# Routed tiles counted in halves: 19 tiles of 256 rows and 4 of 128 in place of 23 of 256

**Trace summary.** One profiled execution on the slowest core, in us unless ns is written; L12 is line 12 of the kernel. 1 busy time (PEld: TensorE's weight loads), 2 busy tenths in 40 slices (PEclk: granted clock), 3 DMA queues, 4 the chain that ended last, 5 costly groups with the idle time before them and its releaser, 6 DMA issues.

```text
span 964.4 us, 16076 instructions
## 1 busy us (share of the span) xinstructions
PE 913.5 (95%) x6037; PEld 829.5 (86%) x6037; DVE 534.6 (55%) x929; ACT 490.0 (51%) x797; POOL 234.5 (24%) x135
## 2 busy tenths in 40 slices
PE   6999998999999999999999999982999999999995
PEld 3778776888888888889999999981899999999995
DVE  4754446322232234225467667655677777777772
ACT  4533234322242223225455555532788888888882
POOL 2010003030010000001112333323144444444443
PEclk9799999899999999999999999995899999999998
DMA  7210003979223002004455655404788888888873
GB/s 252 63 54 1 1 1 125 267 177 268 63 88 130 0 1 88 0 0 137 151 165 182 197 176 183 135 34 158 230 231 234 235 229 233 232 230 230 232 177 33
DMA packets 55552, 135.60 MB, mean 141 GB/s; under 512 B 8680, under 2 KB 25832, under 8 KB 55502
## 3 DMA queue, kind: packets, MB, share of 16 engines
q1 hardware_dynamic: 43150, 107.48, 36.6%
q0 software_dynamic: 12352, 27.43, 12.8%
HBM read 105.10 MB, written 29.79 MB: 140 GB/s over the span
## 4 chain that ended last, share of the span: by engine, by line
PE 90%; DVE 4%; DMA 2%; ACT 2%; issue 1%; POOL 0%; POOLq 0%; SPq 0%; DVEq 0%; ACTq 0%
PE bank L1145 28%; PE bank L1147 27%; PE bank L1146 27%; PE bank L1509 1%; PE bank L1446 1%; PE bank L1184 1%; DMA routed_x<-rows,small 1%; PE bank L1274 1%; PE bank L1355 1%; DMA big<-routed_x 1%; PE bank L1192 1%; PE bank L1212 1%; PE bank L1427 1%; DVE big L862 0%; DMA big<-in_xT 0%
## 5 line engine op out<-in xcount | busy, mean ns | idle before, releaser
L1145 PE MATMUL bank<-act_hi,w_hi 128*128 128x256 f32 (+2 forms) x912 | 293.6, 322 | 3.2 <-DVE act_lo L983 1.4
L1147 PE MATMUL bank<-act_hi,w_lo 128*128 128x256 f32 (+2 forms) x912 | 287.2, 315 | 0.0
L1146 PE MATMUL bank<-act_lo,w_hi 128*128 128x256 f32 (+2 forms) x912 | 287.1, 315 | 0.0
L624 DVE SCALAR_TENSOR_TENSOR h_lo<-bank,h_hi 128x512 fp32r<-128x512 f32 x192 | 132.3, 691 | 275.5 <-ACT h_hi L368 275.4
L368 ACT ACTIVATE h_hi<-bank 128x512 fp32r<-128x512 f32 x192 | 114.5, 598 | 328.4 <-PE bank L1147 267.4
L1145 PEld LDWEIGHTS bank<-act_hi,w_hi 128*128 128x128 f32 x912 | 175.3, 192 | 15.9 <-DVE act_lo L983 1.8
L1146 PEld LDWEIGHTS bank<-act_lo,w_hi 128*128 128x128 f32 x912 | 175.6, 193 | 10.1
L1147 PEld LDWEIGHTS bank<-act_hi,w_lo 128*128 128x128 f32 x912 | 175.2, 192 | 10.5
L1145 PE MATMUL bank<-h_hi,w_hi 128*128 128x512 f32 (+1 forms) x512 | 179.3, 350 | 2.7 <-DVE h_lo L624 2.7
L1146 PE MATMUL bank<-h_lo,w_hi 128*128 128x512 f32 (+1 forms) x512 | 172.9, 338 | 0.0
L1147 PE MATMUL bank<-h_hi,w_lo 128*128 128x512 f32 (+1 forms) x512 | 172.8, 337 | 0.0
(11 more groups left out here) (161 smaller groups left out, 946.9 us busy)
## 6 DMA issues: line engine op xcount, KB each, us to landing
raw<-in_w_moe SPq DMA_DIRECT2D x92, 512.0 KB, 4.8
raw<-in_w_ex SPq DMA_DIRECT2D x64, 512.0 KB, 4.0
routed_x<-rows POOLq DMA_DIRECT2D x2, 8385.0 KB, 43.3
raw<-in_w_sh SPq DMA_DIRECT2D x12, 512.0 KB, 4.1
big<-routed_x SPq DMA_DIRECT2D x23, 258.0 KB, 3.9
big<-in_moe_b SPq DMA_DIRECT2D x23, 128.0 KB, 5.4
big<-in_cond_w SPq DMA_DIRECT2D x8, 260.0 KB, 4.0
big<-in_xT SPq DMA_DIRECT2D x4, 512.0 KB, 5.0
```

Of the source, the lines that this page charges most:

```text
L624: dve.scalar_tensor_tensor(h_lo[:, u % RING, :], bank[u % RING][:, :], 0.0, h_hi[:, u % RING, :].bitcast(F32), ALU.max, ALU.subtract).then ...
L1145: pe.matmul(out, a_hi, b_hi, start=start, stop=False, skip_group_check=True)
L1146: pe.matmul(out, a_hi, b_lo, start=False, stop=False, skip_group_check=True)
L1147: return pe.matmul(out, a_lo, b_hi, start=False, stop=stop, skip_group_check=True)
```

**Timings so far.**

| what | value |
|---|---|
| median of 3 runs | 967.81 us (966.89 to 969.48) |
| the profiled execution, its own time | 966.21 us |
| its span | 964.4 us |
| TensorE busy | 913.5 us (95%) |
| VectorE busy | 534.6 us (55%) |
| ScalarE busy | 490.0 us (51%) |
| GpSimd busy | 234.5 us (24%) |
| TensorE in the chain that ended last | 90% |

**Computes.**

```python
logits = jnp.einsum('bsh,eh->bse', x, Wr)
probs = jax.nn.softmax(logits, axis=-1)
top_v, top_i = jax.lax.top_k(probs, K)              # K = 2, E = 8
top_v = top_v / jnp.sum(top_v, axis=-1, keepdims=True)
for e in range(E):
    w_e = jnp.sum(jnp.where(top_i == e, top_v, 0.0), axis=-1)
    h = jnp.einsum('bsh,mh->bsm', x, W1[e]) + b1[e]     # 256 -> 1024
    h = jax.nn.gelu(h, approximate=False)
    y = jnp.einsum('bsm,hm->bsh', h, W2[e]) + b2[e]     # 1024 -> 256
    out = out + y * w_e[..., None]
```

**Modification.** The number of tiles stays 23. The last four have 128 rows, and each takes the last odd half of an expert's rows; the other 19 have 256. The table is worked out in two parts, one for each kind of tile. In a short tile the up products still run over 256 columns, while activations, splits, transposes, down products, results and scatter-adds are halved. The rows of a short tile are asked for, and the wait for their buffer stands, ahead of the four quarters of its weights.

```diff
-TILES = (TOKENS * CHOICES + EXPERTS2 * (TILE - 1)) // TILE
+SINGLES = 4
+HALF_TILES = (TOKENS * CHOICES + EXPERTS2 * (P - 1)) // P
+PAIRS = max((HALF_TILES - odd) // 2 + max(0, odd - SINGLES) for odd in range(EXPERTS2 + 1))
+TILES = PAIRS + SINGLES
...
-            def load_tile(t, at, t_before):
+            def load_tile(t, at, t_before, n=SUBS):
...
+                if n < SUBS:
+                    sp.wait_ge(added[at % 2], 16 * SUBS * t_before)
+                    load_tokens(sp, t, at, n)
                 quarter(0)
                 quarter(1)
-                if t_before is not None:
+                if n == SUBS and t_before is not None:
                     sp.wait_ge(added[at % 2], 16 * SUBS * t_before)
-                if at > 1 or t_before is not None:
+                if n == SUBS and (at > 1 or t_before is not None):
                     load_tokens(sp, t, at)
                 quarter(2)
                 quarter(3)
...
-            with sp.Fori(1, (TILES - PEELED) // XT) as i:
+            with sp.Fori(1, (TILES - PEELED) // XT - 1) as i:
...
+            sp.wait_ge(experts_done, 2)
+            sp.wait_ge(tiles_done, 2)
+            for t in range(PAIRS, TILES):
+                load_tile(t, t % XT, t // 2 - 1, 1)
...
                     for h in range(2):
-                        act.activation(bank[u][:, h * TILE:(h + 1) * TILE], bank[u][:, h * TILE:(h + 1) * TILE], ACT.Gelu,
+                        act.activation(bank[u][:, h * TILE:h * TILE + n * P], bank[u][:, h * TILE:h * TILE + n * P], ACT.Gelu,
                                        bias=b1r[:, at, 2 * u + h:2 * u + h + 1]).then_inc(moe_gelu, 1)
                     act.wait_ge(moe_gelu, 2 * (t * UNITS + u) + 2)
-                    act.activation(h_hi[:, u, :], bank[u][:, :], ACT.Copy).then_inc(moe_hi, 1)
+                    act.activation(both(h_hi[:, u, :], n), both(bank[u], n), ACT.Copy).then_inc(moe_hi, 1)
...
+            link(dve.tensor_scalar(r_half, r_end, -float(P), None, ALU.add))
+            link(dve.tensor_tensor(r_cmp, r_half.unsqueeze(2).to_broadcast([P, E8, 8]),
+                                   con[:, C_TILE_ROWS:C_TILE_ROWS + 8].unsqueeze(1).to_broadcast([P, E8, 8]), ALU.is_gt))
+            link(dve.tensor_reduce(r_full, r_cmp, AX_X, ALU.add))
+            link(dve.tensor_tensor(r_odd, r_tiles, r_full, ALU.subtract))
+            link(dve.tensor_tensor_scan(r_alone, ones_w[:, 0:E8], r_odd, 0.0, ALU.mult, ALU.add))
+            link(dve.scalar_tensor_tensor(r_alone, r_alone, float(SINGLES), r_odd, ALU.is_le, ALU.mult))
+            link(dve.tensor_tensor(r_tiles, r_tiles, r_alone, ALU.subtract))
...
+            def spread(count, first, n, base):
...
+            spread(r_tiles, 0, PAIRS, con[:, C_PLACE:C_PLACE + E8])
             for q in range(QUARTERS):
                 split_lo(W_MO, 0, q)
...
+            link(dve.scalar_tensor_tensor(r_full, r_full, float(TILE), con[:, C_PLACE:C_PLACE + E8], ALU.mult, ALU.add))
+            spread(r_alone, PAIRS, SINGLES, r_full)
...
-                    for s in range(SUBS):
+                    for s in range(n):
                         at = slice(h * TILE + s * P, h * TILE + (s + 1) * P)
                         last = product(bank[4 + slot][:, s * D:(s + 1) * D], (h_hi[:, u, at], h_lo[:, u, at]), w,
                                        u == h == s == 0, u == UNITS - 1 and h == 1)
```

More of the change, by code:

```diff
@@ L50 @@
 SLOTS = EXPERTS2 * TOKENS + TILE
+assert PAIRS == 19 and TILES <= 24
 ROW = D + 2
@@ L63, with subs_of, subs_through @@
 ROUTED = CHOICES * SUBS
+def subs_of(t):
+    return SUBS if t < PAIRS else 1
+def subs_through(t):
+    return sum(subs_of(i) for i in range(t % 2, t + 1, 2))
 CV = 8
@@ L95, in program @@
         spare = sb("spare", [P, P], BF16)
-        small = sb("small", [P, 530])
+        small = sb("small", [P, 562])
         te_sb = sb("te_sb", [P, 2 * TE], I32)
@@ L230, in program, with both @@
         b2w = take(2 * SUBS, D).rearrange("p (s u) d -> p s u d", u=SUBS)
+        def both(a, n):
+            return a.rearrange("p (c n) -> p c n", c=2)[:, :, 0:n * P]
         xt_hi, xt_lo = (a[:, :, 0:2 * TILE].rearrange("p c (s n) -> p s c n", s=2) for a in (act_hi, act_lo))
@@ L253, in program @@
         r_tiles, r_end, r_begin, r_te, r_base, r_cmp = take(E8), take(E8), take(E8), take(TE), take(TE), take(E8, 8)
+        r_half, r_full, r_odd, r_alone = (take(E8) for _ in range(4))
         take = pieces(big, 2 * n_reg)
@@ L267, in load_profile, with load_tokens @@
             queue.dma_start(cond_raw[:, b, :], cond_w[bass.ds(prof, 1), :, :].rearrange("a p n -> p (a n)")).then_inc(cond_in[b // 2], 16)
-        def load_tokens(queue, t, at):
+        def load_tokens(queue, t, at, n=SUBS):
             row = queue.value_load(te_sb[0:1, bass.ds(t + TE, 1)], min_val=0, max_val=SLOTS - TILE)
-            queue.dma_start(xt[:, at, :, :], routed_x[bass.ds(row, TILE), :].rearrange("(u p) r -> p u r", p=P))\
+            queue.dma_start(xt[:, at, 0:n, :], routed_x[bass.ds(row, n * P), :].rearrange("(u p) r -> p u r", p=P))\
                  .then_inc(xt_in[at], 16)
@@ L348, in _ @@
                 load_tile(t, t % XT, t // 2 - 1)
-            with sp.Fori(1, (TILES - PEELED) // XT) as i:
+            with sp.Fori(1, (TILES - PEELED) // XT - 1) as i:
                 for j in range(XT):
                     load_tile(XT * i + PEELED + j, (PEELED + j) % XT, 2 * i + (PEELED + j) // 2 - 1)
-            sp.wait_ge(added[0], 16 * SUBS * (TILES - TILES // 2))
-            sp.wait_ge(added[1], 16 * SUBS * (TILES // 2))
+            sp.wait_ge(experts_done, 2)
+            sp.wait_ge(tiles_done, 2)
+            for t in range(PAIRS, TILES):
+                load_tile(t, t % XT, t // 2 - 1, 1)
+            sp.wait_ge(added[0], 16 * subs_through(TILES - 1))
+            sp.wait_ge(added[1], 16 * subs_through(TILES - 2))
         @block.scalar
@@ L568, in _, with tokens_hi, routed_step @@
                 split_hi(W_MO, 0, q)
-            def tokens_hi(t, slot):
+            def tokens_hi(t, slot, n=SUBS):
                 act.wait_ge(tokens_ready, t + 1)
-                act.activation(xt_hi[:, slot, :, :], bank[6].rearrange("p (c n) -> p c n", c=DC), ACT.Copy).then_inc(tokens_hi_done, 1)
-            def routed_step(t, slot, at, n_in, last):
+                act.activation(xt_hi[:, slot, :, 0:n * P], both(bank[6], n), ACT.Copy).then_inc(tokens_hi_done, 1)
+            def routed_step(t, slot, at, n_in, last, n=SUBS):
                 act.wait_ge(b_in[at], 32 * n_in)
@@ L578, in routed_step @@
                     if u == 1 and not last:
-                        tokens_hi(t + 1, 1 - slot)
+                        tokens_hi(t + 1, 1 - slot, n)
                     act.wait_ge(moe_ready, t * UNITS + u + 1)
                     for h in range(2):
-                        act.activation(bank[u][:, h * TILE:(h + 1) * TILE], bank[u][:, h * TILE:(h + 1) * TILE], ACT.Gelu,
+                        act.activation(bank[u][:, h * TILE:h * TILE + n * P], bank[u][:, h * TILE:h * TILE + n * P], ACT.Gelu,
                                        bias=b1r[:, at, 2 * u + h:2 * u + h + 1]).then_inc(moe_gelu, 1)
                     act.wait_ge(moe_gelu, 2 * (t * UNITS + u) + 2)
-                    act.activation(h_hi[:, u, :], bank[u][:, :], ACT.Copy).then_inc(moe_hi, 1)
+                    act.activation(both(h_hi[:, u, :], n), both(bank[u], n), ACT.Copy).then_inc(moe_hi, 1)
                     if not last:
@@ L596, in _ @@
             for t in range(TILES - XT, TILES):
-                routed_step(t, t % 2, t % XT, t // XT + 1, t == TILES - 1)
+                routed_step(t, t % 2, t % XT, t // XT + 1, t == TILES - 1, 1)
         @block.vector
@@ new lines, in _ @@
+            link(dve.tensor_reduce(r_full, r_cmp, AX_X, ALU.add))
[4 more added lines that the diff above has]
+            def spread(count, first, n, base):
+                link(dve.tensor_tensor_scan(r_end, ones_w[:, 0:E8], count, 0.0, ALU.mult, ALU.add))
+                link(dve.tensor_tensor(r_begin, r_end, count, ALU.subtract))
+                past, own, rows_at = (a[:, first:first + n, :] for a in (r_past, r_own, r_from))
+                iota_t = con[:, C_IOTA:C_IOTA + n].unsqueeze(2).to_broadcast([P, n, E8])
+                dve.tensor_tensor(past, r_end.unsqueeze(1).to_broadcast([P, n, E8]), iota_t, ALU.is_le)
+                link(dve.tensor_tensor(own, r_begin.unsqueeze(1).to_broadcast([P, n, E8]), iota_t, ALU.is_le))
+                link(dve.tensor_reduce(r_te[:, first:first + n], past, AX_X, ALU.add))
+                link(dve.tensor_scalar(r_te[:, first:first + n], r_te[:, first:first + n], float(E8 - 1), None, ALU.min))
+                dve.tensor_copy(te_sb[:, first:first + n], r_te[:, first:first + n]).then_inc(experts_done, 1)
+                dve.tensor_tensor(own, own, past, ALU.subtract)
+                link(dve.scalar_tensor_tensor(r_begin, r_begin, -float(TILE), base, ALU.mult, ALU.add))
```

(81 more changed lines are left out.)

**After the run.** New time over old: 0.9921, so faster.

The kernel after the change takes 960.29 us (median of 4 runs, 958.72 to 962.22), the kernel before 967.89 us beside it: a ratio of 0.9921, 95% interval 0.9907 to 0.9934, or 7.6 us less. Measured a second time, on the same chip as the last experiment, it took 960.78 us against 967.39 us (0.9935, interval 0.9921 to 0.9948).

What follows compares the result with a forecast made beforehand. TensorE, which never stops in the steady routed stretch, was taken as the bound: -12.1 (matmuls) - 0.5 (tail) + 2.6 (table) + 2 (ScalarE and weight traffic) = -8.0 us, so 960 us, range 956 to 965.

Steps and rivals of the forecast that it cites:

- 102 matmuls off TensorE's chain: Four short tiles: 24 down matmuls fewer in each, 2 transposes fewer in three, at 0.119 us each: 12.1 us saved.
- The start: Ahead of the first token split: seven more VectorE operations (1.5 us), second table (3 us), 1.9 us hidden: +2.6 us.
- The short tiles: Short steps still loading or splitting weights: ScalarE and DMA each need about 8.7 us against TensorE's 8.8; +2 us for both.
- the case in which it fails: Short tiles: rows awaiting a scatter-add hold back each tile's weights some 4 us, 16 us lost, 976 us; slower: chance 0.03.
- The tail: End of the kernel: one VectorE result and one scatter-add issue fewer, about 0.5 us saved.

Runs made afterwards that it cites:

- the last experiment: Kernel after the change with the table's second part behind the first token split and own row buffers for tiles 20, 21 and 22: 955.15 us, ratio 0.9877.

**Why the prediction was right.**

The change was forecast to bring the kernel from 967.8 to 960 us, and it came to 960.3. The time was right to 0.3 us, while three terms of the sum were off by 0.65 to 0.95 us each, and one of them had the wrong cause. The gain itself was forecast rightly, in cause and size; that the errors of the three nearly cancel is luck.

**The main cause of the gain: 102 matmuls off TensorE's chain.** The forecast took their spacing from a stretch in which TensorE never stops (421 in 50 us, 0.119 us each) and got 12.1 us. With the 96 down products alone put back, and everything else left as light as the change makes it, the kernel took 968.3 us in place of 960.3, level with the 967.9 us of the kernel before (it still loses 3.2 us at the start, and still gains 0.7 by the six transposes and 1.5 in the tail). With the two losses below removed, by moving the second part of the table and giving the last three tiles row buffers of their own, the stretch from the first up product to the last matmul was 264.76 us, against 276.73 before the change: 11.97 of the 12.14 us.

**The start, forecast at +2.6 us, measured +3.25.** The forecast added what VectorE does more ahead of the first tile's last weight split (1.5 us) to the second part of the table behind it (3 us), and took off the 1.9 us for which VectorE had waited there. That path was right: counted from the slot numbers, the last weight split ends 1.73 us later than before (17.01 against 15.28 us; the seven new operations take 1.54 us themselves), the second part holds up the token split by 3.45 us more, and 1.73 + 3.45 - 1.92 = 3.26. Too small were the two sizes, that of the second part above all. Its fifteen operations run from 677.72 to 681.25 us, and the first of them takes 1.01 us in place of 0.16: it ends 0.03 us behind a product of GpSimd that ran at the same time.

Seen from TensorE, the seven operations alone delay the first transpose by only 0.44 us, as the rows, and not the table, come last there; the second part costs the other 2.81 us. With it moved behind the first token split the stretch from the first transpose to the first up product went back from 5.34 to 2.53 us exactly.

The Trainium skill, page "VectorE: DVE Perf Modes", section "The TRN2 errata — SBUF-src ops pay a fixed extra latency per instruction", gives (N + 151) / 0.96 ns for a float32 addition of two tensors with N elements per partition, and checks it at 512 and 2,048. The trace agrees for the table's two-tensor operations: 0.31 us at 152 elements (the formula gives 0.316) and 0.19 us at 32 (0.191). It tells why the table's arithmetic for 4 tiles still takes 2.5 us (678.76 to 681.25) where the same operations for 19 tiles take 3.6 (663.12 to 666.68): the fixed part of each operation is most of it.

**The short tiles, forecast at +2 us, measured +2.8: the step with the wrong cause.** The forecast charged 2 us because the weight traffic and ScalarE would come close to the 8.8 us of a short tile. (For ScalarE it gave 8.7 us; the terms that it listed, four splits, eight activations and four copies, add up to 8.3.) Close they came (ScalarE 8.15 of 9.00 us, DMA share 0.94, measured with row buffers of their own), and the tiles still went by at 8.86 us each. What cost the time was the wait for a row buffer. A tile's rows may be asked for once the scatter-add of the tile four before has landed. The last full tile's second scatter-add, issued at 921.27 us, took 7.79 us to land; the rows of the last tile were asked for at 929.79 us, and TensorE, which needed them at about 930, stood idle for 1.92 us, with smaller gaps behind it. In a second profiled execution of the same kernel the wait was 1.59 us. With row buffers of their own for the last three tiles that wait was gone and the time fell from 960.3 to 958.1 us. The prediction had named this wait only for the case in which it fails, and through the weights: that the rows, asked for first, would hold the weights back by 4 us in each short tile, to 976 us. The weights of one tile were in fact held back that long (ScalarE waited 4.3 us once and 1.4 us once), but ScalarE works a tile ahead of TensorE and nearly all of it was hidden: behind the wait of 4.3 us TensorE had a gap of 0.26 us. With the rows put behind the second quarter of the weights ScalarE's waits vanished, TensorE's waits for rows grew to 3.1 us, and the kernel took 961.8 us.

**The tail, forecast at -0.5 us, measured -1.45.** The forecast gave 0.5 us to one result and one scatter-add issue; that is little more than the result, as the two of before took 0.88 us together. In the trace of before the last two issues start at 955.38 and 957.25 us, 1.87 us apart, and now there is one, which starts another 0.39 us sooner behind the last matmul. Against that, the end of the span comes 7.96 us behind the last issue and not 7.15. It was the smallest term, and it came to nearly three times its size.

Together: 0.65 and 0.8 us more were lost than forecast, and 0.95 us more gained. The four stretches measure -7.55 us where the forecast's sum was -8.0.

**What to carry to other kernels.**

- Work taken off the engine that never waits is worth its spacing, count times the distance between starts in a full stretch, as long as the others can follow. Check the faster pace against every loop that returns a buffer, not only against the busy shares: here a loop over a scatter-add of 7.8 us came last, while engines at 90% of their time did not. The same loop can bite in a full tile: in one execution a scatter-add of 9.08 us made TensorE wait 1.56 us.
- Small dependent operations cost by their number. Put those that nobody needs yet behind the ones that release the next engine: fifteen operations cost 2.8 us ahead of the first token split (the first of them held up beside a product of GpSimd), and nothing behind it.
- A long wait on an engine that works ahead is no evidence of loss. ScalarE's 4.3 us left a gap of 0.26 us on TensorE.

**What the runs showed of the hardware.**

**A fall of the clock behind a wait.** With the rows of a short tile asked for behind the second quarter of its weights, TensorE sat idle for 2.41 us, did some ten matmuls 0.12 us apart, and then sixteen 0.21 us apart before it was back at 0.12: the granted clock was 0.66 over 933 to 938 us. The slow sixteen cost about 1.5 us (16 x 0.094). In the kernel after the change it sat idle for 1.92 us at the same place and the clock stayed at 1.00; with the table moved it was 1.71 us, and in the second profile of the kernel after the change 1.59 us, with no fall either. The fall was seen once, and the execution with the fall also had an idle time of 0.73 us some ten us earlier; which of the two brought the fall, if either did, is not shown. The slow spacing is the lower of the clock's two levels, 1.2 GHz, by the Trainium skill, page "TensorE: Matmul & The Clock Gate", section "Wait — 56ns, not 53.3ns?": 256 columns / 1.2 GHz are 0.213 us, and the trace agrees. For the upper level, 2.4 GHz, the same section's 2.5 ns on top of 256 / 2.4 give 0.109 us, and this kernel's matmuls stand 0.119 us apart at clock 1.00; the measured spacing is the one that the sums here use.

**VectorE and GpSimd hold each other up.** GpSimd's product of 128x512 takes 1.04 us in most of the full tiles; at 676.75 us, started while VectorE's last weight split still ran, it takes 1.95 us. VectorE's small operation behind that split then takes 1.01 us and ends at 678.73 us, 0.03 us behind the product. The five traces with the second part ahead of the token split all show the 1.01 us and the 0.03 us; in the two in which it stands behind that split, when the product has ended, the same operation takes 0.16 us. So some 0.85 us of the second part is put down to the overlap and not to the table; no run moved GpSimd's product alone.
